# A recurrent kernel whose second scan takes its input products two steps at a time, in 256-column matmuls

## The edit

The tiles x2_hi and x2_lo hold two steps, laid out as half, step, sequence, so that the two steps of one half are 256 adjacent columns. The banks R, Z and C hold both steps' sums (512 columns), and each step's gates read and write their own columns. The sum of x2 and its two parts are made once for two steps. The products of x2 for R and Z of a pair are issued at the end of odd iterations; those for C stand in even iterations, between Z and C of the state. In even iterations all of C comes ahead of the rest of OUT and of M.

```diff
-        x2_hi = sb("x2_hi", [P, 2, KC * B], F16)
-        x2_lo = sb("x2_lo", [P, 2, KC * B], F16)
+        x2_hi = sb("x2_hi", [P, 2, KC, 2, B], F16)
+        x2_lo = sb("x2_lo", [P, 2, KC, 2, B], F16)
...
+        def of_step(bank, t):
+            return bank.rearrange("p (c s b) -> p c s b", s=2, b=B)[:, :, t % 2, :]
+
+        def pair(j):
+            return X[:, 2 * j:2 * j + 2, :, :].rearrange("p s c b -> p c s b")
+
+        def halves(tile):
+            return tile.rearrange("p (c b) -> p c b", b=B)
+
...
-            def residual_two(t):
-                pool.wait_ge(x_scaled, t // GROUP + 1)
-                pool.wait_ge(l1_loaded[t % SLOTS], 16 * (t // SLOTS + 1))
-                pool.tensor_tensor(flat(X[:, t, :, :]), flat(X[:, t, :, :]), L1T[:, t % SLOTS, :], ALU.add
-                                   ).then_inc(x2_ready, 1)
-
-            def input_lo(t):
-                pool.wait_ge(x2_hi_ready, t + 1)
-                pool.tensor_tensor(x2_lo[:, t % 2, :], flat(X[:, t, :, :]), x2_hi[:, t % 2, :], ALU.subtract
+            def residual_two(j):
+                pool.wait_ge(x_scaled, 2 * j // GROUP + 1)
+                for t in (2 * j, 2 * j + 1):
+                    pool.wait_ge(l1_loaded[t % SLOTS], 16 * (t // SLOTS + 1))
+                x = X[:, 2 * j:2 * j + 2, :, :].rearrange("p s c b -> p (s c b)")
+                at = 2 * j % SLOTS
+                pool.tensor_tensor(x, x, L1T[:, at:at + 2, :].rearrange("p s n -> p (s n)"), ALU.add
+                                   ).then_inc(x2_ready, 2)
+
+            def input_lo(j):
+                pool.wait_ge(x2_hi_ready, j + 1)
+                pool.tensor_tensor(x2_lo[:, j % 2, :, :, :], pair(j), x2_hi[:, j % 2, :, :, :], ALU.subtract
                                    ).then_inc(x2_lo_ready, 1)
 
             residual_two(0)
-            residual_two(1)
             input_lo(0)
             for t in range(T + 2):
                 s, u = t - 1, t - 2
-                if t + 2 < T:
-                    residual_two(t + 2)
-                if t + 1 < T:
-                    input_lo(t + 1)
+                if t + 2 < T and t % 2 == 0:
+                    residual_two(t // 2 + 1)
+                if t + 1 < T and t % 2 == 1:
+                    input_lo(t // 2 + 1)
...
-            def gate(dst, bank, func, column, b, ready):
+            def gate(dst, src, func, column, b, ready):
                 for f in range(KC):
-                    last = nc.scalar.activation(dst[:, f * B:(f + 1) * B], bank[:, f * B:(f + 1) * B], func,
+                    last = nc.scalar.activation(dst[:, f, :], src[:, f, :], func,
                                                 bias=b[:, f:f + 1], scale=undo_sum[:, column:column + 1])
                 last.then_inc(ready, 1)
 
-            def input_hi(t):
-                act.wait_ge(x2_ready, t + 1)
-                nc.scalar.activation(x2_hi[:, t % 2, :], flat(X[:, t, :, :]), ACT.Copy).then_inc(x2_hi_ready, 1)
+            def input_hi(j):
+                act.wait_ge(x2_ready, 2 * j + 2)
+                nc.scalar.activation(x2_hi[:, j % 2, :, :, :], pair(j), ACT.Copy).then_inc(x2_hi_ready, 1)
...
+                if t + 1 < T and t % 2 == 1:
+                    input_hi(t // 2 + 1)
                 if t < T:
                     act.wait_ge(c_sum, t + 1)
...
-                    nc.vector.tensor_tensor(rh_hi[:, :], rT, h, ALU.mult).then_inc(rh_hi_ready, 1)
-                    nc.vector.tensor_tensor(rh, rT, h, ALU.mult).then_inc(rh_ready, 1)
+                    rT, zT = of_step(R_ps, t), of_step(Z_ps, t)
+                    nc.vector.tensor_tensor(halves(rh_hi), rT, halves(h), ALU.mult).then_inc(rh_hi_ready, 1)
+                    nc.vector.tensor_tensor(halves(rh), rT, halves(h), ALU.mult).then_inc(rh_ready, 1)
...
-            def reset_input(t):
-                pe.wait_ge(x2_lo_ready, t + 1)
-                if t >= 1:
-                    pe.wait_ge(rh_ready, t)
-                part(R_ps, block_at(R0), x2_hi[:, t % 2, :], x2_lo[:, t % 2, :], 0, 12, True)
-
-            def update_input(t):
-                if t >= 1:
-                    pe.wait_ge(zc_ready, t)
-                part(Z_ps, block_at(Z0), x2_hi[:, t % 2, :], x2_lo[:, t % 2, :], 0, 12, True)
-
-            def candidate_input(t):
-                if t >= 1:
-                    pe.wait_ge(c_ready, t)
-                part(C_ps, block_at(C0), x2_hi[:, t % 2, :], x2_lo[:, t % 2, :], 0, 12, True)
+            def inputs(bank, chunk, j):
+                hi, lo = (x[:, j % 2, :, :, :].rearrange("p c s b -> p c (s b)") for x in (x2_hi, x2_lo))
+                part(bank.rearrange("p (c n) -> p c n", c=KC), block_at(chunk), hi, lo, 0, 12, True)
+
+            def reset_input(j):
+                pe.wait_ge(x2_lo_ready, j + 1)
+                if j >= 1:
+                    pe.wait_ge(rh_ready, 2 * j)
+                inputs(R_ps, R0, j)
+
+            def update_input(j):
+                if j >= 1:
+                    pe.wait_ge(zc_ready, 2 * j)
+                inputs(Z_ps, Z0, j)
+
+            def candidate_input(j):
+                if j >= 1:
+                    pe.wait_ge(c_ready, 2 * j)
+                inputs(C_ps, C0, j)
+
+            HIDx, OUTx, Mx = (halves(bank[:, 0:KC * B]) for bank in (HID_ps, OUT_ps, M_ps))
+            Mh, Ph = halves(M_ps[:, KC * B:]), halves(P_ps[:, 0:KC * B])
+            state = halves(h2_hi), halves(h2_lo)
+            latent = halves(h3_hi), halves(h3_lo)
+            reset = halves(rh_hi), halves(rh_lo)
 
             pe.wait_ge(w_lo_ready, CHUNKS)
             pe.wait_ge(mod_ready, 2 * NG)
             reset_input(0)
             update_input(0)
-            candidate_input(0)
             for t in range(T + 1):
                 s = t - 1
-                x_hi, x_lo = x3_hi[:, s % 2, :], x3_lo[:, s % 2, :]
+                first = t % 2 == 0
+                x = halves(x3_hi[:, s % 2, :]), halves(x3_lo[:, s % 2, :])
                 if t < T:
                     pe.wait_ge(state_hi, t + 1)
-                    part(R_ps, block_at(R0 + 1), h2_hi, h2_lo, 0, 8)
+                    part(of_step(R_ps, t), block_at(R0 + 1), *state, 0, 8)
                     pe.wait_ge(state_lo, t + 1)
-                    part(R_ps, block_at(R0 + 1), h2_hi, h2_lo, 8, 12).then_inc(r_sum, 1)
-                    part(Z_ps, block_at(Z0 + 1), h2_hi, h2_lo, 0, 12).then_inc(z_sum, 1)
+                    part(of_step(R_ps, t), block_at(R0 + 1), *state, 8, 12).then_inc(r_sum, 1)
+                    part(of_step(Z_ps, t), block_at(Z0 + 1), *state, 0, 12).then_inc(z_sum, 1)
+                if t < T and first:
+                    candidate_input(t // 2)
+                    pe.wait_ge(rh_hi_ready, t + 1)
+                    part(of_step(C_ps, t), block_at(C0 + 1), *reset, 0, 8)
                 if s >= 0:
                     pe.wait_ge(x3_lo_ready, s + 1)
                     if s >= 1:
                         pe.wait_ge(hid_ready, s)
-                    part(HID_ps, fused_at(0, 0), x_hi, x_lo, 0, 12, True)
+                    part(HIDx, fused_at(0, 0), *x, 0, 12, True)
                     if s >= 1:
                         pe.wait_ge(out_ready, s)
-                    part(OUT_ps, fused_at(0, 1), x_hi, x_lo, 0, 8, True)
+                    part(OUTx, fused_at(0, 1), *x, 0, 8, True)
                 if t < T:
-                    pe.wait_ge(rh_hi_ready, t + 1)
-                    part(C_ps, block_at(C0 + 1), rh_hi, rh_lo, 0, 8)
+                    if not first:
+                        pe.wait_ge(rh_hi_ready, t + 1)
+                        part(of_step(C_ps, t), block_at(C0 + 1), *reset, 0, 8)
+                    else:
+                        pe.wait_ge(rh_lo_ready, t + 1)
+                        part(of_step(C_ps, t), block_at(C0 + 1), *reset, 8, 12).then_inc(c_sum, 1)
                 if s >= 0:
-                    part(OUT_ps, fused_at(0, 1), x_hi, x_lo, 8, 12)
+                    part(OUTx, fused_at(0, 1), *x, 8, 12)
                     if s >= 1:
                         pe.wait_ge(om_ready, s)
-                    part(M_ps, block_at(MX0), x_hi, x_lo, 0, 5, True)
-                if t < T:
+                    part(Mx, block_at(MX0), *x, 0, 5, True)
+                if t < T and not first:
                     pe.wait_ge(rh_lo_ready, t + 1)
-                    part(C_ps, block_at(C0 + 1), rh_hi, rh_lo, 8, 12).then_inc(c_sum, 1)
+                    part(of_step(C_ps, t), block_at(C0 + 1), *reset, 8, 12).then_inc(c_sum, 1)
                 if s >= 0:
-                    part(M_ps, block_at(MX0), x_hi, x_lo, 5, 12)
+                    part(Mx, block_at(MX0), *x, 5, 12)
                     pe.wait_ge(latent_hi, s + 1)
-                    part(HID_ps, fused_at(1, 0), h3_hi, h3_lo, 0, 8)
+                    part(HIDx, fused_at(1, 0), *latent, 0, 8)
                     pe.wait_ge(latent_lo, s + 1)
-                    part(HID_ps, fused_at(1, 0), h3_hi, h3_lo, 8, 12).then_inc(hid_sum, 1)
```

(44 more changed lines are left out.)

## What the kernel has to compute

```python
x = x + rnn(x, cond)               # layer 0: tanh scan
x = x + modulated_matmul(x, cond)  # layer 1
# layer 2, per step t, on x2; h starts as cond
z = sigmoid([x_t, h] @ Wz + bz)
r = sigmoid([x_t, h] @ Wr + br)
c = tanh([x_t, r * h] @ Wh + bh)
h_new = (1 - z) * h + z * c        # output of step t
h = tanh(h_new @ Wp + bp) if (t + 1) % 4 == 0 and t < 63 else h_new   # "propagation"
# layer 3, per step s, on x3 = x2 + h_new; g starts as cond
hid, out = split(sigmoid([x_s, g] @ w + b))
memory = x_s @ wx + bx + hid * (g @ wh + bh)
g = out * g + (1 - out) * tanh(memory)
```

## Baseline

| | before |
|---|---|
| median of 3 | 751.11 us (750.35 to 754.02) |
| the profiled execution, its own time | 750.82 us |
| its span in the trace | 748.9 us |
| TensorE matmul busy | 710.1 us, 95% |
| VectorE busy | 514.4 us, 69% |
| ScalarE busy | 419.1 us, 56% |
| GpSimd busy | 394.6 us, 53% |
| TensorE on the chain that ended last | 85% |
| mean granted TensorE clock | 0.987 |

### Profiler output for the unedited kernel

One profiled execution on the slowest core, in us unless ns is written; L12 is line 12 of the kernel. 1 busy time (PEld: TensorE's weight loads), 2 busy tenths in 40 slices (PEclk: granted clock), 3 DMA queues, 4 the chain that ended last, 5 costly groups with the idle time before them and its releaser, 6 DMA issues.

```text
span 748.9 us, 24975 instructions
## 1 busy us (share of the span) xinstructions
PE 710.1 (95%) x10580; PEld 669.9 (89%) x10580; DVE 514.4 (69%) x1206; ACT 419.1 (56%) x1072; POOL 394.6 (53%) x486
## 2 busy tenths in 40 slices
PE   9999999099999999999999999999999999999995
PEld 9999997034489999999999999999999999999995
DVE  3669574385357777777777777777777777777774
ACT  2333335500056666676666666666666666666663
POOL 1400000951046757676666666666666666666664
PEclk9999999699999999999999999999999999999999
DMA  9944544134320101011010101101010101100010
GB/s 365 379 158 150 184 154 151 51 154 175 142 73 16 45 18 50 19 42 46 23 45 18 44 24 44 45 18 51 17 44 17 52 16 46 44 3 30 3 38 22
DMA packets 44059, 56.40 MB, mean 75 GB/s; under 512 B 2732, under 2 KB 36268, under 8 KB 42924
## 3 DMA queue, kind: packets, MB, share of 16 engines
q1 hardware_dynamic: 43372, 53.75, 20.0%
q10 hardware_dynamic: 576, 1.06, 0.4%
HBM read 29.63 MB, written 25.17 MB: 73 GB/s over the span
## 4 chain that ended last, share of the span: by engine, by line
PE 85%; DVE 7%; DMA 3%; ACT 2%; issue 1%; POOL 1%; SPq 0%; POOLq 0%; ACTq 0%; DVEq 0%
PE bank L681 85%; DMA x_rows<-X 3%; ACT bank L403 2%; DVE E L567 1%; DVE h_hi L588 1%; DVE h_lo L615 1%; DVE p_state L588 1%; DVE W_hi L496 1%; DVE W_lo L499 1%; DMA E<-x_rows 1%; DVE X L560 1%; DVE xmax L504 0%; POOL X L373 0%; DVE mod L577 0%; ACT hT L398 0%
## 5 line engine op out<-in xcount | busy, mean ns | idle before, releaser
L681 PE MATMUL bank<-x_hi,W_hi 128*128 128x128 f16 x1536 | 219.5, 219 | 4.1 <-POOL x_lo L380 2.6
L681 PE MATMUL bank<-x_hi,W_lo 128*128 128x128 f16 x1536 | 219.5, 219 | 0.0
L681 PE MATMUL bank<-h_hi,W_hi 128*128 128x128 f16 x1340 | 185.7, 219 | 0.8
L681 PE MATMUL bank<-h_hi,W_lo 128*128 128x128 f16 x1340 | 185.6, 219 | 0.0
L681 PEld LDWEIGHTS bank<-x_hi,W_hi 128*128 128x128 f16 x1536 | 150.2, 98 | 5.5 <-POOL x_lo L380 3.0
L681 PEld LDWEIGHTS bank<-x_hi,W_lo 128*128 128x128 f16 x1536 | 150.3, 98 | 0.0
L681 PE MATMUL bank<-x_lo,W_hi 128*128 128x128 f16 x1536 | 148.4, 219 | 0.0
L403 ACT ACTIVATE bank<-bank,small,undo_sum 128x128 f32<-128x128 f32 x286 | 106.5, 430 | 69.5 <-PE bank L681 68.7
L681 PEld LDWEIGHTS bank<-h_hi,W_hi 128*128 128x128 f16 x1340 | 130.7, 98 | 3.4 <-DVE h_hi L588 3.4
L681 PE MATMUL bank<-h_lo,W_hi 128*128 128x128 f16 x1340 | 129.6, 219 | 3.5 <-DVE h_lo L615 3.5
L681 PEld LDWEIGHTS bank<-h_hi,W_lo 128*128 128x128 f16 x1340 | 131.1, 98 | 0.0
(11 more groups left out here) (91 smaller groups left out, 1327.3 us busy)
## 6 DMA issues: line engine op xcount, KB each, us to landing
l_rows<-mod SPq DMA_DIRECT2D x32, 256.0 KB, 2.0
L1T<-l_rows SPq DMA_DIRECT2D x64, 128.0 KB, 2.1
x_rows<-X SPq DMA_DIRECT2D x30, 256.0 KB, 6.8
E<-x_rows SPq DMA_DIRECT2D x15, 512.0 KB
out_x<-X SPq DMA_DIRECT2D x15, 512.0 KB, 2.9
X<-in_x SPq DMA_DIRECT2D x3, 2048.0 KB, 25.9
E<-in_w SPq DMA_DIRECT2D x1, 1792.0 KB, 17.2
E<-in_w SPq DMA_DIRECT2D x1, 1536.0 KB, 12.1
```

Source lines behind the costliest of these rows:

```text
L681: return nc.tensor.matmul(dst, lhsT, rhs, start=start, stop=True, skip_group_check=True)
```

## Expected

TensorE was taken to set the time where the change acts. About 1.37 us in each of 32 odd steps, +44 us, less 3 us for the wider products, gave 751 + 41 = 792 us, range 780 to 801.

## On the chip

New time over old: 1.0462, so slower.

The changed kernel took 786.83 us (785.12 to 787.39, 6 runs) against 751.64 us for the kernel before in the same runs: 1.0462 times as long, 95% interval 1.0444 to 1.0479, 35.2 us more.

The account below looks back on a forecast made before the run.

Parts of the forecast that it names:

- TensorE bounds the scans, and the products of x2 were the filler of the chain: Where the change acts, TensorE sets the time; 2.01 us of x2 products stood between OUT and the next state products.
- 1.1 to 1.2 us of wait for x3_lo per odd step: In odd steps TensorE has only 1.34 us of R and Z before HID, while x3_lo comes 2.45 us after OUT.
- Another 0.2 us per odd step for rh_hi, behind the memory's tanh and the latent: At the reset state's products in odd steps: rh_hi ends about 3.8 us after OUT, products arrive at 3.65, 0.2 us more.
- Two to three ns per product that goes, 3 us in all: Products of x2 fall from 2,304 to 1,152 with twice the columns, saving 2 to 3 ns each, about 3 us.
- That odd steps would be held by nothing (748 us, if the tiles come early enough): If x3 and rh tiles come early enough through tighter overlap, no stall opens: 748 us; chance of faster 0.04.

## Afterwards

### Why the prediction was right, but for one term

The forecast was 792 us (780 to 801) and slower with a chance of 0.93; the kernel went from 751.64 to 786.83 us, 35.2 us more.

**The main cause.** In its odd steps the change leaves TensorE without work while the chain behind OUT runs: ScalarE's out gate, its copy of the hi part of x3, GpSimd's product with out and the lo part of x3. Before, 36 products of x2 (2.01 us) stood at the start of every step; now odd steps begin with the state's R and Z (1.34 us), and x3_lo is there 2.45 us after OUT, as it always was. TensorE stands 1.16 us in each of 32 odd steps, 37.1 us. With the x2 products issued per step again in the old order, and all two-step operations of the other engines kept, the wait was gone and the kernel took 756.21 us; with GpSimd's sum per step as well, 751.94 us against 752.28 for the kernel before. (The 4 us between these two are no part of the changed kernel's loss: there the longer GpSimd sum ran beside VectorE's lo part of the propagated state, which took 0.687 us, and in the changed kernel it takes 0.425 us as before.) With only the candidate's twelve products of the odd step put back at its start, the wait shrank to 0.5 us and the kernel took 772.42 us.

What ties x3_lo to OUT is order, not data: ScalarE makes x3_hi only after the out gate, and GpSimd makes x3_lo only after its product with out. Whether another order there would remove the loss was not tried.

**TensorE bounds the scans, and the products of x2 were the filler of the chain (independent work that TensorE has while the other engines finish): right.** TensorE's matmul busy time is 714.3 us after 710.1, so the loss is mostly idle time; even steps have more filler than before and gain nothing by it.

**1.1 to 1.2 us of wait for x3_lo per odd step: right**, 1.16 us at 532.50 to 535.00 in the trace.

**Another 0.2 us per odd step for rh_hi, behind the memory's tanh and the latent: this is the step that failed.** It made the sum 1.37 us per odd step, 44 us; measured were 1.16 us, 37 us, and no second wait. The forecast had rh_hi end 3.8 us after OUT and TensorE come to it at 3.65, which is 0.15 us and was taken as 0.2. TensorE did come at 3.63 us, but rh_hi ends 3.44 us after OUT, 0.19 us before it is asked for. The chain was taken link by link from a step of the old order, and the change itself shortens it: in even steps it issues C earlier, so the new state is ready earlier beside OUT, GpSimd's sum for x3 ends 0.54 us behind OUT in place of 1.04, ScalarE's copy of x3 no longer waits for it, and out gate to tanh takes 1.84 us in place of 2.10. The other 0.08 us is that VectorE starts rh_hi that much before the latent's hi part ends. The traces show this order of events; no run took the earlier C back alone. The chain itself was rightly named: when odd steps were given older x3 to multiply, which takes the wait for x3_lo away, TensorE waited 0.97 us for rh_hi instead and the kernel still took 784.40 us. The term was some 6 us of the 41 us forecast.

**Two to three ns per product that goes, 3 us in all: right.** Twelve 256-column products take 1.31 us, twelve of 128 columns 0.67: 109.2 ns against 111.7 for two. The Trainium skill says the same (TensorE: Matmul & The Clock Gate, section "Wait — 56ns, not 53.3ns?"): warm matmuls start the time of their columns at 2.4 GHz plus about 2.5 ns apart. By it, halving the count of products with the same columns saves only that fixed part; the trace agrees, at 2.5 ns. With the changed order and 128-column products the kernel took 788.58 us (ratio to before 1.0485, against 1.0462 with wide ones), so the time of the whole kernel can't tell the 2.9 us from nothing. In the traces four steps take 35.81 us with 128-column products in that order and 35.66 with wide ones, which makes 2.5 us over 64 steps.

The corrected sum is 32 x 1.16 - 2.9 = 34.2 us; 35.2 were measured. By the longer count, four steps in the traces, it closes: 33.46 us before and 35.81 with the new order and 128-column products make 1.17 us per odd step, 37.6 us, and less the 2.5 us of the width that is 35.1 us.

**That odd steps would be held by nothing (748 us, if the tiles come early enough): no.** The memory's tanh and rh_hi did come sooner, by 0.26 and some 0.3 us, which is why the second wait stayed away; but x3_lo still came 2.45 us after OUT, and 1.16 us of wait stayed.

### What to carry to other kernels

When TensorE works through a recurrence without a gap, look at each independent product not only as cost but as filler: work out how many microseconds of it stand between a result and the first product that wants what is made of it, in every step of the new order. Batching two steps' products moves filler from one step into the other; here the fixed cost saved was 2.2 to 2.5 ns per pair of products and the gap that opened was 1.16 us per pair of steps. When a wait is priced from the rows of the old trace, ask for each link of the chain what released it there, and whether the change moves that too: here C was issued earlier in even steps, the chain to rh_hi came out 3.44 us long in place of 3.8, and the second wait of the forecast never opened.

### What the runs showed that was not expected

GpSimd's longer sum can hold up VectorE. With the x2 products back per step and the 1.27 us two-step sum kept, VectorE's subtraction of two SBUF tiles took 0.687 us in 15 of 15 places instead of 0.425, ended about 0.29 us after GpSimd's sum did, and cost the kernel 4 us (756.21 us). With GpSimd's sum made per step (0.73 us each, over before the subtraction began) it was 0.425 us again and the kernel took 751.94 us. The Trainium skill, SBUF — State Buffer, section "Who interferes with whom", says that a VectorE instruction with two SBUF inputs contends with a GpSimd instruction that reads SBUF; the runs agree: the end of the subtraction goes with the end of GpSimd's sum. In the changed kernel itself this costs TensorE nothing: the same subtraction keeps 0.425 us in all 15 places, and the wait for it is 3.5 us as before. The lo part of the latent, the other such subtraction, does take 0.85 us in 29 of its 63 places, beside GpSimd's 1.16 us subtraction for two steps, but it still ends before TensorE wants it.
